# Layer 0: the maximum jobs of a block of keys stand ahead of the block's score units

### What does this kernel compute?

```python
Q = (q_in @ wq + bq).reshape(Bq, Sq, H, HD)
Kp = (k_in @ wk + bk).reshape(Bq, Sk, H, HD)
V = (v_in @ wv + bv).reshape(Bq, Sk, H, HD)
scores = jnp.einsum('bqhd,bkhd->bhqk', Q, Kp) / jnp.sqrt(jnp.float32(HD))
if causal:
    scores = jnp.where(mask, scores, -jnp.inf)
a = jax.nn.softmax(scores, axis=-1)
o = jnp.einsum('bhqk,bkhd->bqhd', a, V).reshape(Bq, Sq, Dm)
return o @ wo + bo
```

### What does the change do?

The number of jobs that have to be in the order ahead of a unit is worked out from the end of the unit's block in layer 0, instead of from the unit itself. So all jobs that were due during a block come ahead of its first unit. No job, unit or operand changes.

```diff
         for i in range(unit_at[gi], unit_at[gi + 1]):
-            part = (i + 1 - unit_at[gi]) / size
+            last = max(k for k in range(i, unit_at[gi + 1]) if units[k][3] == units[i][3]) if a.layer == 0 else i
+            part = (last + 1 - unit_at[gi]) / size
             want = first_at[gi + 1] + int(np.ceil(part * (first_at[gi + 2] - first_at[gi + 1]))) + lead
             while at < min(want, len(first)):
                 out.append(first[at])
                 at += 1
             out.append(("unit",) + units[i])
```

### Where does the old version spend its time?

One profiled execution on the slowest core, in us unless ns is written; L12 is line 12 of the kernel. 1 busy time (PEld: TensorE's weight loads), 2 busy tenths in 40 slices (PEclk: granted clock), 3 DMA queues, 4 the chain that ended last, 5 costly groups with the idle time before them and its releaser, 6 DMA issues. The chain is left out here.

```text
span 1214.8 us, 14644 instructions
## 1 busy us (share of the span) xinstructions
PE 1021.4 (84%) x5453; PEld 628.1 (52%) x5453; DVE 687.1 (57%) x1052; ACT 544.1 (45%) x965; POOL 148.3 (12%) x112
## 2 busy tenths in 40 slices
PE   4685787888999898566999998278989989999898
PEld 2343344343223321325999997145547865554586
DVE  4662545866777771344676664445546338755643
ACT  1052433345665667224878884143424222334431
POOL 7004214003000100040000000700001030000200
PEclk8697989999999999876999999588989999989999
DMA  4977643192500000154666661202000081020001
GB/s 115 168 118 132 112 85 78 24 139 53 148 1 1 1 1 1 35 211 158 222 211 223 209 217 65 67 0 88 18 1 1 1 177 32 1 105 0 1 1 35
DMA packets 87958, 98.85 MB, mean 81 GB/s; under 512 B 18808, under 2 KB 76608, under 8 KB 87648
## 3 DMA queue, kind: packets, MB, share of 16 engines
q1 hardware_dynamic: 86352, 93.73, 31.3%
q0 software_dynamic: 1536, 4.20, 1.1%
HBM read 78.44 MB, written 23.07 MB: 84 GB/s over the span
## 5 line engine op out<-in xcount | busy, mean ns | idle before, releaser
L971 DVE TENSOR_REDUCE negmax<-a_bank 128x1 f32<-128x1024 f32 (+2 forms) x240 | 260.6, 1112 | 105.5 <-PE a_bank L624 61.3
L1381 ACT ACTIVATE probs<-b_bank 128x512 f32<-128x512 f32 (+1 forms) x296 | 166.1, 588 | 178.0 <-PE b_bank L662 116.1
L662 PE MATMUL b_bank<-arena 99*128 99x512 bf16 (+3 forms) x384 | 130.8, 366 | 36.7 <-DMA arena<-shift_parts 18.9
L624 PE MATMUL a_bank<-arena 96*128 96x512 bf16 (+3 forms) x384 | 116.0, 375 | 31.5 <-DVE negmax L971 14.1
L683 PE MATMUL o_bank<-probs,vx 128*32 128x512 f32 (+4 forms) x646 | 129.4, 585 | 1.1 <-ACT probs L1381 1.1
L662 PEld LDWEIGHTS b_bank<-arena 99*128 99x128 bf16 x384 | 36.8, 98 | 129.3 <-ACT probs L1381 55.4
L752 PE MATMUL b_bank<-parts_r,arena_r 128*128 128x256 f32 x720 | 99.6, 293 | 4.0 <-ACT probs L1439 2.4
L752 PEld LDWEIGHTS b_bank<-parts_r,arena_r 128*128 128x128 f32 x720 | 92.3, 195 | 10.3 <-ACT probs L1439 6.6
L764 PE MATMUL a_bank<-arena_r 128*128 128x256 f32 x720 | 89.6, 284 | 0.0
L764 PEld LDWEIGHTS a_bank<-arena_r 128*128 128x128 f32 x720 | 87.1, 191 | 0.0
L624 PEld LDWEIGHTS a_bank<-arena 96*128 96x128 bf16 x384 | 33.5, 102 | 101.4 <-DVE negmax L971 45.8
(11 more groups left out here) (190 smaller groups left out, 1514.1 us busy)
## 6 DMA issues: line engine op xcount, KB each, us to landing
arena<-in_L_xattn_e_w SPq DMA_DIRECT2D x30, 1024.0 KB, 5.4
arena<-scratch_k SPq DMA_DIRECT2D x72, 128.0 KB, 5.1
arena<-scratch_q SPq DMA_DIRECT2D x48, 128.0 KB, 5.9
arena_r<-scratch_kr SPq DMA_DIRECT2D x24, 256.0 KB, 10.1
scratch_k<-parts_b SPq DMA_DIRECT2D x12, 384.0 KB, 4.3
scratch_kr<-parts_r SPq DMA_DIRECT2D x8, 512.0 KB, 3.1
sent<-in_ctx SPq DMA_DIRECT2D x15, 256.0 KB, 5.5
oT<-sent SPq DMA_DIRECT2D x15, 256.0 KB, 4.1
```

Of the source, the lines that this page charges most:

```text
L624: mm = pe.matmul(pair[:, at:at + n], q, k, start=(i == 0), stop=(i == len(ps) - 1 and not a.causal))
L662: mm = pe.matmul(bank[:, at:at + w], k, q, start=(i == 0), stop=(i == len(ps) - 1 and not a.causal))
L971: dve.tensor_reduce(negmax[:, gi % 2, qt, j:j + a.per_job], scores, AX.X, ALU.max, negate=True).then_inc(*a_free.next(step))
L1381: act.activation(prob_bufs[n % ring][:, 0:w], b_slot(key)[:, 0:w], ACT.Exp, scale=a.scale)\
```

### How fast was the old version?

| what | value |
|---|---|
| median of 3 runs (lowest to highest) | 1217.46 us (1217.43 to 1221.63) |
| the profiled execution, its time | 1216.54 us |
| the profiled execution, its span | 1214.8 us |
| TensorE matmul busy | 1021.4 us (84%) |
| VectorE busy | 687.1 us (57%) |
| ScalarE busy | 544.1 us (45%) |
| stretch 320 to 360 us (in ca0): TensorE, VectorE, ScalarE busy | 37.87, 30.63, 27.54 of 40 us |
| granted TensorE clock in that stretch, as a share of full speed | 1.00 |

### What was expected?

The prediction took a ring of TensorE and ScalarE through the two b_bank tiles to bound steady ca0. About -13 us in ca0 blocks, +6 us for triples and 0 for sa0 made -7 us: 1210 us, 8 times in 10 between 1198 and 1222.

### Faster or slower?

New time over old: 1.0073, so slower.

| | before | after |
|---|---|---|
| median of 8 runs each (lowest to highest), us | 1217.45 (1214.23 to 1221.63) | 1226.90 (1225.33 to 1230.44) |
| ratio, 95% interval | | 1.0073 (1.0049 to 1.0098) |
| span of the profiled execution, us | 1214.8 | 1224.7 |

The change makes the kernel slower by 0.73%, some 9 us.

The account below looks back on a forecast made before the run.

Parts of the forecast that it names:

- a gain of 13 us in the steady blocks of the cross attention: In ca0, 56 blocks in seven of eight groups carry jobs and each gains about 0.23 us: about -13 us.
- 6 us back for places where three maximum jobs meet two bank pairs: One block per ca0 group has three max jobs; the third waits about 0.9 us, 7 times: about +6 us.
- the self-attention at zero: In sa0, one block per group has three max jobs, with shorter reductions; other work and saved waits offset them: 0.
- The waits of max jobs for reductions, which were to go away in exchange: Some of the 14.1 us that max jobs wait for reductions before the change was to go away, offsetting sa0's bursts.
- The gain of a steady block: A ca0 block falls from 3.32 us to 3.05 to 3.1 us, a gain of about 0.23 us.
- The order: In a ca0 block: pv, unit, unit, max, max, unit, unit, with 0.9 us of max work covering the exponentials.
- ScalarE would start earlier: In ca0 the units follow pv at once, without the 0.45 us max job between them that delays ScalarE.
- The slower way that was named: VectorE leaves no slack: pairs wait 0.3 us each, triples 1 us in sa0 too; 1226 us. Slower by over 0.5%: 0.19.

### Why was the prediction wrong?

The forecast was 1210 us, with a gain of 13 us in the steady blocks of the cross attention, 6 us back for places where three maximum jobs meet two bank pairs, and the self-attention at zero. Measured were 1226.90 us against 1217.45 us.

**The main cause** is one group. In the last group of the self-attention, 18 jobs of the cross attention go with only 11 units, so the new rule puts seven maximum jobs of 128x1024 ahead of the first unit. With the change in this group alone the kernel took 1228.54 us against 1220.74 us (ratio 1.0060); with the change everywhere but there, 1220.61 us (ratio 1.0000). Between the same two exponentials around the group 20.35 us became 27.31 us with the change there alone. VectorE was the limit there (19.66 of 20.4 us busy); its work stayed (19.96 us), and its idle time grew from 0.74 to 7.34 us. During the burst TensorE gives ScalarE no units for 7.25 us, and during the units behind it gives VectorE nothing to reduce.

**The step that failed** is "in sa0 one block of every group has three too, with shorter reductions, but there much else fills the time ... I put both together at 0". It took 10 jobs for 11 units in every self-attention group. In the last one the jobs are the next attention's: 18, with reductions of 1.13 us and more each, and seven in a row. The diff's own formula, worked out at that border, has this number: the first block's share 4/11 of 18 jobs is 6.5, rounded up to 7. The waits of max jobs for reductions, which were to go away in exchange, grew from 14.1 to 28.5 us (9.8 us of it beside a memset of GpSimd, where the kernel before waited 12.2 us for a DMA). For the other seven self-attention groups the zero held, though by the formula two blocks of each have three maximum jobs, not one: with the change everywhere but in the last group the kernel took 1220.61 us, with the change in the cross attention alone 1221.67 us, and 1220.74 us before, all within the noise.

**The gain of a steady block was right in its mechanism, too small in size; the sum over a group was wrong.** The order was forecast, and so was that ScalarE would start earlier: a block took 2.89 us in place of 3.32 us, more than the 0.23 us of the forecast. But a group of eight blocks went only from 27.10 to 26.68 us, 0.42 us, where 8 times 0.23 less 0.9 us makes 0.9 us. The forecast took every block at 3.32 us; in the group that was followed block by block only three of eight were, and the others took 3.04 to 3.89 us. In the seventh group the jobs run out halfway, so the 56 blocks were some four too many. A block with three maximum jobs took 4.32 us, with ScalarE idle for 1.71 us, and the block behind it 4.48 us (3.67 and 3.89 us at these places before). The second was not in the forecast: the transpose that normalises the previous group takes one of the same two bank pairs, so two maximum jobs beside it are three users again. And the border to the first cross-attention group is 2.2 us longer, as two more of its maximum jobs stand ahead of the first unit. In the cross attention alone the change made no difference that can be measured, 1221.67 us against 1220.74 us (ratio 1.0007, 0.9974 to 1.0039).

**The slower way that was named** came out close in time (1226 us) and not in kind, so its nearness is luck: it laid the loss on every pair and triple. All of those together cancelled against the gains, within 0.4%; the loss sat in one group.

**What the forecast had not counted** is the clock. Over the group the granted clock was 0.75 with the bursts there alone, 0.77 in the changed kernel, and 1.00 before. When, with the bursts kept, the maximum matmuls of the first cross-attention group were issued twice, the clock stayed at 1.00 and the stretch fell from 27.31 to 25.00 us, with more matmuls. So some 2.3 us of the loss, by one profile of each, are put down to half-speed matmuls behind the bursts (with the bursts there alone the granted clock was 0.50 from 232 to 238 us); the rest is the lost overlap itself. With reductions over half of the scores, at a full clock in both orders, the bursts still lengthened the stretch by 3.65 us (15.93 to 19.58 us), so long reductions alone aren't the cause.

What stays open: no run capped the burst of seven alone, so its share and that of the two shorter bursts behind it in the same group are not told apart. From one profile to another the self-attention differs by up to 2.3 us at the same place even where the order is the same (the exponential ahead of the group began at 224.54, 226.17 and 226.87 us in three runs); the reason was not looked for. And why the seventh cross-attention group lost 3 us in the changed kernel, but only 1.07 us with the change in the cross attention alone, was not tried further: in the changed kernel its granted clock was 0.88, in the other run 1.00 (1.00 in the kernel before).

### What carries over to other kernels?

When a rule of order is rounded to larger units, work out its largest burst at the borders between stages, where the jobs of one stage go with the units of another; a burst longer than the buffers between the engines (here seven jobs on two pairs) turns overlap into series. Count every user of the buffers in question, the rare ones too. Moving work off the chain between two engines does pay (2.89 against 3.32 us here), as long as the moved pieces still fit the buffers.

### What did the runs show of the hardware that was not expected?

TensorE's clock fell to half although the engine paused for less than a microsecond at a time. In the burst it ran one max job of 0.61 us every 1.13 us and waited for VectorE in between. From 232 to 238 us the granted clock was 0.50, the lower of its two levels, 1.2 and 2.4 GHz, while TensorE was busy for 5.90 of the 6 us; over the 10.5 us behind the burst it was 0.66 in the mean. With the matmuls doubled in the same burst, 2.17 us of every 2.35 us, it stayed at 1.00. The run with the burst alone:

```profile
226.90:234.70 7.80, 5.24 (x20) 1.18 (x22) 7.39 (x7) 0.57 (x1) 0.00 (x0) 0.79 0.00 0
232.00:238.00 6.00, 5.90 (x29) 1.67 (x30) 3.41 (x3) 2.18 (x4) 0.00 (x0) 0.50 0.00 0
234.70:245.20 10.50, 8.73 (x42) 2.55 (x42) 7.04 (x15) 3.47 (x7) 0.00 (x0) 0.66 0.00 0
```

The Trainium skill, page "TensorE: Matmul & The Clock Gate", part "Part 1: The HAM clock gate (the "warmup" mystery)", puts it so: "the default state is throttled, and activity releases the throttle." The traces agree: 0.75 over the group with the burst, 1.00 with the same order and more matmuls.

Matmuls that compute nothing new thus made their stretch 2.3 us shorter, in one profile of each. The time of the whole run doesn't prove a gain from it (1226.38 us, in another set than the 1228.54 us), so it isn't advice.

In the changed kernel a CAST of VectorE over 128x16 values, 0.17 us long elsewhere, took 11.24 us beside a GpSimd memset of 13.75 us and ended when the memset did (116.40 and 116.36 us). In the kernel before no CAST fell into the memset. What it cost is not shown, as the kernel before waited 12.23 us for a DMA at the same place.
